# A decoder layer: up products of the experts on rounded parts, bias rows loaded per tile, weight rounding moved into the first round, last stage normalised by ScalarE

**Profile.** One profiled execution on the slowest core, in us unless ns is written; L12 is line 12 of the kernel. 1 busy time (PEld: TensorE's weight loads), 2 busy tenths in 40 slices (PEclk: granted clock), 3 DMA queues, 4 the chain that ended last, 5 costly groups with the idle time before them and its releaser, 6 DMA issues.

```text
span 1502.6 us, 27935 instructions
## 1 busy us (share of the span) xinstructions
PE 1295.6 (86%) x8082; PEld 858.6 (57%) x8159; DVE 1049.4 (70%) x3195; ACT 671.8 (45%) x1771; POOL 678.0 (45%) x933
## 2 busy tenths in 40 slices
PE   4489899899899899899899898842999999999980
PEld 2266576576576576576576565442566665666650
DVE  5778767767767767767767767687566666666656
ACT  1166656656656656656656656522112112121210
POOL 2135425425425424524534524305466666666654
PEclk9689999999999999999999999965999999999995
DMA  4300000000000001001001000463132222322327
GB/s 158 99 2 15 29 29 15 29 29 15 29 30 15 29 9 35 29 2 43 29 1 43 2 1 30 163 230 120 36 49 45 46 48 43 49 43 48 47 41 227
DMA packets 58268, 74.46 MB, mean 50 GB/s; under 512 B 9104, under 2 KB 45456, under 8 KB 57776
## 3 DMA queue, kind: packets, MB, share of 16 engines
q1 hardware_dynamic: 42096, 54.21, 10.7%
q0 software_dynamic: 16064, 18.93, 7.8%
HBM read 51.06 MB, written 22.05 MB: 49 GB/s over the span
## 4 chain that ended last, share of the span: by engine, by line
PE 65%; DVE 17%; ACT 8%; issue 7%; DMA 2%; POOL 1%; SPq 0%; DVEq 0%; POOLq 0%; ACTq 0%
PE PS L700 16%; PE PS L633 10%; PE PS L723 7%; PE PS L617 7%; PE PS L544 6%; ACT arena L790 5%; PE PS L607 4%; DVE arena L987 3%; PE PS L534 2%; ACT w3L L766 2%; PE PS L479 2%; PE PS L714 2%; PE PS L505 2%; PE PS L471 2%; DVE w3H L996 1%
## 5 line engine op out<-in xcount | busy, mean ns | idle before, releaser
L1371 POOL TENSOR_SCALAR arena<-arena 128x512 f32<-128x512 f32 (+3 forms) x512 | 277.3, 546 | 414.4 <-DVE arena L992 411.1
L790 ACT ACTIVATE arena<-arena 128x512 f32<-128x512 f32 (+3 forms) x512 | 285.4, 558 | 158.4 <-DVE arena L987 154.3
L700 PE MATMUL PS<-arena 128*128 x572 | 271.3, 597 | 0.7 <-DVE arena L1240 0.7
L987 DVE CUSTOM_DVE_ANT_0 arena<-PS,cst 128x512 f32<-128x512 f32 (+3 forms) x512 | 243.6, 476 | 9.9 <-PE PS L607 9.8
L617 PE MATMUL PS<-cst,arena 128*128 128x128 f32 x1280 | 224.7, 288 | 19.1 <-ACT arena L809 10.5
L607 PE MATMUL PS<-w3L 64*128 64x512 f32 (+3 forms) x1536 | 190.2, 353 | 12.5 <-DVE arena L987 12.1
L617 PEld LDWEIGHTS PS<-cst,arena 128*128 128x128 f32 x1280 | 142.2, 143 | 101.1 <-issue 47.1
L871 ACT ACTIVATE hTH<-PS 128x512 fp32r<-128x512 f32 x71 | 42.4, 597 | 323.8 <-PE PS L714 323.8
L1410 POOL DMA_INDIRECT sum_rows<-arena,scatter_l x71 | 114.7, 1616 | 116.3 <-DVE arena L1264 110.1
L633 PE MATMUL PS<-arena 128*64 128x512 f32 (+3 forms) x1024 | 154.8, 443 | 8.9 <-DVE w3L L902 8.1
L809 ACT ACTIVATE arena<-PS 128x512 f32<-128x512 f32 (+3 forms) x256 | 110.2, 430 | 112.6 <-PE PS L617 112.6
(11 more groups left out here) (158 smaller groups left out, 2146.9 us busy)
## 6 DMA issues: line engine op xcount, KB each, us to landing
arena<-in_xT SPq DMA_DIRECT2D x8, 512.0 KB, 3.7
arena<-in_cT SPq DMA_DIRECT2D x8, 512.0 KB, 4.7
arena<-in_x SPq DMA_DIRECT2D x8, 512.0 KB, 3.9
x_rows<-arena SPq DMA_DIRECT2D x8, 512.0 KB, 3.0
sum_rows<-arena SPq DMA_DIRECT2D x8, 512.0 KB, 4.1
arena<-in_W3T SPq DMA_DIRECT2D x1, 4096.0 KB, 15.4
arena<-in_W1T SPq DMA_DIRECT2D x4, 1024.0 KB, 18.7
arena<-in_b SPq DMA_DIRECT2D x2, 2048.0 KB, 10.8
```

The lines of the kernel that those rows point to most:

```text
L700: last = mm(PS[:, bank + h, :], xgT[:, h, k * P:(k + 1) * P], w_e[:, k * FF:(k + 1) * FF], start=k == 0, stop=k == DC - 1)
L790: A(prob[:, b, 0:n], prob[:, b, 0:n], ACT.Exp, bias=smin[:, b:b + 1], scale=-1.0, accum_out=ssum[:, b:b + 1]).then_inc(a_e, 1)
L987: V.tensor_tensor_reduce(prob[:, b, 0:n], PS[:, score_bank(r, u), 0:n], cst[:, C_MASK + SEQ - n:C_MASK + SEQ], 1.0, 3.0 * FAR, ALU.add, AL ...
L1371: G.tensor_scalar(prob[:, b, 0:n], prob[:, b, 0:n], sinv[:, b:b + 1], 1.0, ALU.mult, ALU.mult).then_inc(g_n, 1)
```

**Timings so far.**

| stretch (us) | PE busy | DVE busy | ACT busy | POOL busy | granted PE clock | DMA share |
|---|---|---|---|---|---|---|
| 40 to 70, end of the prologue | 12.48 of 30 | 22.86 | 5.53 | 4.11 | 0.61 | 0.41 |
| 110 to 250, rounds | 131.54 of 140 | 104.98 | 89.94 | 60.53 | 1.00 | 0.07 |
| 980 to 1000, epilogue | 13.22 of 20 | 18.06 | 8.76 | 1.21 | 0.77 | 0.41 |
| 1100 to 1400, tile loop | 299.26 of 300 | 192.15 | 58.64 | 187.55 | 1.00 | 0.29 |
| 1480 to 1503, last stage | 0.00 of 23 | 15.73 | 0.00 | 9.61 | 0.50 | 0.62 |

**Reference program.**

```python
# x, ctx: (8, 512, 256); 16 heads; 8 experts, 2 per token
def attn(x):        # linear attention, 16 heads of 16
    q, k, v = x @ Wq + bq, x @ Wk + bk, x @ Wv + bv
    q, k = elu(q) + 1, elu(k) + 1
    return merge(q @ (k.T @ v)) @ Wp + bp                   # per head
def xattn(x, c):    # 16 heads of 64, causal; r = round to fp8 e4m3
    q = r(x) @ r(W_Q) + b_Q; k = r(c) @ r(W_K) + b_K; v = r(c) @ r(W_V) + b_V
    return softmax(mask(q @ k.T / 8)) @ v @ W_O + b_O       # per head
def moe(x):         # dense in the reference; the two chosen experts count
    w, e = softmax_top2(x @ Wg.T)
    h = silu(x @ W1[e].T + b1[e]) * (x @ W2[e].T + b2[e])   # 256 -> 512
    return sum(w * (h @ W3[e].T + b3[e]))                   # 512 -> 256
x = layernorm(x + attn(x))
x = layernorm(x + xattn(x, ctx))
x = layernorm(x + moe(x))
```

**Modification.**

- Tile loop: both up products take three fp32r products of a rounded part and a rest (six matmuls of 512 columns in place of two in fp32); the down product takes four fp32 matmuls of 256 columns in place of twelve in fp32r. ScalarE makes the rounded part of the rows, DVE the rest.
- The bias rows of both up products are loaded for each tile (two broadcasts, 512 KB together) by the sync queue, where all experts' biases lay in SBUF. A row and its two gates lie in one row of 258 numbers, so there is one gather per tile, into one of four row buffers; DVE picks the gate.
- Routing: both up matrices are rounded and split in place of the down matrix. ScalarE and DVE split the first; for the second TensorE subtracts (identity and negated identity) and ScalarE copies. Four of the eight rests on DVE stand behind the lists, and so does the table of experts ahead of the last wait. GpSimd makes five of eight parts of a list chunk, ScalarE three.
- Start: only half of the K and Q weights is rounded ahead of round 0; the other halves, all V weights and the split of the output weights lie in round 0 as DVE and ScalarE steps. The loads are reordered, and the additions of GpSimd in the prologue go to DVE.
- Last stage: ScalarE normalises with a scale and a shift; each partition holds two neighbouring rows (2 KB pieces).

```diff
-        w1_sb, w2_sb = view(1, NE * DC * FF), view(1, NE * DC * FF)
+        w1H = sb("w1H", [P, NE * DC * FF], F32R)
+        w2H = sb("w2H", [P, NE * DC * FF], F32R)
+        w1L, w2L = (sb(name, [P, NE * DC * FF], F32R) for name in ("w1L", "w2L"))
...
+ROUND_STEPS = {2: (2, 0), 3: (2, 1), 4: (2, 2), 5: (2, 3), 6: (3, 0), 7: (3, 1), 8: (3, 2), 9: (3, 3),
+               10: (4, 0), 12: (4, 1), 14: (4, 2), 16: (4, 3), 17: (4, 4), 18: (5, 0), 19: (5, 1), 20: (5, 2), 21: (5, 3)}
+WO_HIGH, WO_REST = {27: 0, 30: 1}, {35: 0, 43: 1}
...
+            sp.wait_ge(r_tab, 1)
+            for n in range(MOE_TILES):
+                if n >= 2:
+                    sp.wait_ge(m_vb, n - 1)
+                e = sp.value_load(expert[0:1, n:n + 1], min_val=0, max_val=NE - 1)
+                sp.dma_start(b1_t[:, n % 2, :], b1[ds(e * FF, FF)].partition_broadcast(P)).then_inc(s_b[n % 2], 16)
+                sp.dma_start(b2_t[:, n % 2, :], b2[ds(e * FF, FF)].partition_broadcast(P)).then_inc(s_b[n % 2], 16)
...
-                sp.dma_start(xx[:, i % DEPTH], sum_d[a:a + n, :].rearrange("(a p) d -> p a d", p=P)).then_inc(c_in[i % DEPTH], 16)
+                sp.dma_start(xx[:, i % DEPTH], sum_d[a:a + n, :].rearrange("(p a) d -> p a d", p=P)).then_inc(c_in[i % DEPTH], 16)
...
+            def w2_rest(e):
+                pe.wait_ge(r_w2h, e + 1)
+                for n in range(2):
+                    half = 2 * e + n
+                    part = slice(half * FF, (half + 1) * FF)
+                    if half >= 3:
+                        pe.wait_ge(r_w2l, half - 2)
+                    bank = PS[:, REST_BANKS[half % 3], :]
+                    mm(bank, ident, w2_raw[:, part], start=True, stop=False)
+                    mm(bank, neg_ident[:, :], w2H[:, part], start=False, stop=True).then_inc(p_w2, 1)
...
-            def up(e, h, bank, w, done):
+            def up(e, h, bank, w_high, w_low, done):
+                wH, wL = (w[:, ds(e * (DC * FF), DC * FF)] for w in (w_high, w_low))
                 for k in range(DC):
-                    last = mm(PS[:, bank + h, :], xgT[:, h, k * P:(k + 1) * P], w_e[:, k * FF:(k + 1) * FF],
-                              start=k == 0, stop=k == DC - 1)
+                    for n, (x_part, w_part) in enumerate(((xgTH, wH), (xgTH, wL), (xgTL, wH))):
+                        last = mm(PS[:, bank + h, :], x_part[:, h, k * P:(k + 1) * P], w_part[:, k * FF:(k + 1) * FF],
+                                  start=k == 0 and n == 0, stop=k == DC - 1 and n == 2)
...
             def down(e, s, nth, h, bank_read, value):
                 pe.wait_ge(bank_read, value)
-                pe.wait_ge(m_hl, at(s, 1, 1))
+                pe.wait_ge(m_hs, at(s, 1, 1))
+                w_e = w3_sb[:, ds(e * (FC * DIM), FC * DIM)]
                 for f in range(FC):
-                    for n, (h_part, w_part) in enumerate(((hTH, wH), (hTH, wL), (hTL, wH))):
-                        last = mm(PS[:, 6, 0:DIM], h_part[:, f * P:(f + 1) * P], w_part[:, f * DIM:(f + 1) * DIM],
-                                  start=f == 0 and n == 0, stop=f == FC - 1 and n == 2)
+                    last = mm(PS[:, 6, 0:DIM], hT[:, f * P:(f + 1) * P], w_e[:, f * DIM:(f + 1) * DIM],
+                              start=f == 0, stop=f == FC - 1)
...
+            def rest_w2(e):
+                for half in (2 * e, 2 * e + 1):
+                    act.wait_ge(p_w2, half + 1)
+                    A(w2L[:, half * FF:(half + 1) * FF], PS[:, REST_BANKS[half % 3], :], ACT.Copy).then_inc(r_w2l, 1)
...
+                for m in range(POOL_HOT, HOT):
+                    A(code_hot[:, c % 2, m, LIST_COLS:], tile_hot[:, c % 2, m], ACT.Copy, scale=float((c * HOT + m) % ROWTILES))
...
+            def tokens_high(s, nth, h):
+                act.wait_ge(m_xt, at(s, 1, 1))
+                A(xgTH[:, h, :], PS[:, 0, 0:DIM], ACT.Copy).then_inc(m_xh, 1)
...
+            def tokens_rest(s, nth, h):
+                ve.wait_ge(m_xh, at(s, 1, 1))
+                V.tensor_tensor(xgTL[:, h, :], PS[:, 0, 0:DIM], xgTH[:, h, :].bitcast(F32), ALU.subtract).then_inc(m_xs, 1)
...
             def gate_bias(s, nth, h):
-                e = expert_of(s)
+                ve.wait_ge(s_b[h], at(nth, 32, 32))
                 ve.wait_ge(m_g, at(s, 1, 1))
-                V.tensor_tensor(g_s[:, h, :], PS[:, 1 + h, :], b1_b[:, ds(e * FF, FF)], ALU.add).then_inc(m_gb, 1)
+                V.tensor_tensor(g_s[:, h, :], PS[:, 1 + h, :], b1_t[:, h, :], ALU.add).then_inc(m_gb, 1)
...
-            def hidden_rest(s, nth, h):
-                ve.wait_ge(m_hs, at(s, 1, 1))
-                V.tensor_tensor(hTL[:, :], PS[:, 5, :], hTH[:, :].bitcast(F32), ALU.subtract).then_inc(m_hl, 1)
...
                 ve.wait_ge(c_rs, i + 1)
-                    V.tensor_scalar(oo[:, i % STORES, t, :], xx[:, h, t, :], mv4[:, h, t, 0:1], rstd4[:, h, t:t + 1], ALU.subtract, ALU.mult)\
-                     .then_inc(c_o, 1)
+                V.scalar_tensor_tensor(shift4[:, i % DEPTH], mv4[:, i % DEPTH, :, 0], -1.0, rstd4[:, i % DEPTH], ALU.mult, ALU.mult)\
+                 .then_inc(c_sh, 1)
```

More of the change, by code:

```diff
@@ L103 @@
              + [(2 * TT * p + n, job, p + 2) for p in range(PAIRS - 2) for n, job in ((3, "K"), (6, "Q"))])
+TABLE_FIRST = [(9 if job == ("V", 1) else n, *job) for n, *job in TABLE_OWN for job in [tuple(job)]]
 TABLE_TAIL = [(3, "wo", 0), (4, "wo", 1), (6, "wo", 2), (8, "wo", 3), (15, "x2T", 0), (18, "x2T", 1), (21, "gate", 0)]
@@ L116, in __init__ @@
         self.tail_norm, self.ahead_norm = norms, norms + (1 if tail else 0)
-        self.table = sorted(TABLE_OWN * own + TABLE_TAIL * tail + TABLE_NEXT * ahead)
+        first = own and not tail
+        self.table = sorted((TABLE_FIRST if first else TABLE_OWN) * own + TABLE_TAIL * tail + TABLE_NEXT * ahead)
     def number(self, job, k=0):
@@ L160 @@
 PRODUCTS = NB * PER_ROUND
+PROLOGUE = ([("kv", t) for t in range(TT)] + [("q", 0), ("q", 1), ("vTk", 0), ("vTkWp", 0), ("y", 0), ("y", 1),
+                                               ("K", 0), ("x1T", 0), ("x1T", 1), ("Q", 0)])
+V0_SLOT = 7
+WEIGHT_PARTS = (("K", 0), ("Q", 0), ("V", 0), ("K", 1), ("Q", 1), ("V", 1))
+ROUND_STEPS = {2: (2, 0), 3: (2, 1), 4: (2, 2), 5: (2, 3), 6: (3, 0), 7: (3, 1), 8: (3, 2), 9: (3, 3),
+               10: (4, 0), 12: (4, 1), 14: (4, 2), 16: (4, 3), 17: (4, 4), 18: (5, 0), 19: (5, 1), 20: (5, 2), 21: (5, 3)}
+WO_HIGH, WO_REST = {27: 0, 30: 1}, {35: 0, 43: 1}
 PRODUCT_BANKS = (7, 3)
+REST_BANKS = (4, 5, 6)
 def bank_of(number):
@@ L350, in decoder_kernel @@
         ds = bass.ds
-        N_WRAW = 12
-        raw_w = [(w, wt, k, n) for w, wt in ((WK, wK), (WQ, wQ), (WV, wV)) for k in range(DC) for n in range(2)]
+        raw_of, rounded_of = dict(K=WK, Q=WQ, V=WV), dict(K=wK, Q=wQ, V=wV)
         @block.sync
         def _(sp):
-            sp.dma_start(cst[:, :], consts).then_inc(s_const, 16)
             def load_transposed(i):
@@ L369, in _ @@
[L369 to L373, removed]
-            load_rows(0)
[L375 to L380, removed]
+            load_raw(0)
@@ L518, in proj_k @@
                     pe.wait_ge(g_cq, at(r.i, 1, 2))
+                if r.i == 0 and p == PAIRS // 2:
+                    pe.wait_ge(s_wcvt, 4)
                 for k in range(DC):
@@ L525, in proj_q @@
                     wait_read(pe, r.number("x1T", 1))
+                if r.i == 0 and p == PAIRS // 2:
+                    pe.wait_ge(s_wscaled, 2)
                 for k in range(DC):
@@ L531, in proj_v @@
                 B7 = PS[:, bank_of(r.number("V", p)), :]
+                if r.i == -1:
+                    pe.wait_ge(s_wcvt, 3)
+                if r.i == 0 and p == PAIRS // 2:
+                    pe.wait_ge(s_wcvt, 6)
                 for t in range(TT):
@@ L644, in run @@
                         product(r, job, k)
+                    if r.i == 0 and u + 1 == V0_SLOT:
+                        product(prologue(), "V", 0)
                     transposes(r, u + 1)
@@ L649, in run @@
                         product(r, job, k)
-            pe.wait_ge(s_wq, 16 * 2)
-            for _, job, k in prologue().table:
+            for job, k in PROLOGUE:
                 if (job, k) == ("kv", 0):
-                    pe.wait_ge(s_wlin, 16 * 6)
+                    pe.wait_ge(s_wkv, 16 * 2)
+                elif (job, k) == ("q", 0):
+                    pe.wait_ge(s_wq, 16 * 2)
+                elif job == "vTkWp":
+                    pe.wait_ge(s_wp, 16 * 2)
+                elif (job, k) == ("K", 0):
+                    pe.wait_ge(s_wcvt, 1)
                 elif (job, k) == ("x1T", 0):
                     pe.wait_ge(s_cb, 3)
-                elif (job, k) == ("K", 0):
-                    pe.wait_ge(s_wo, 16 * 6)
                     pe.wait_ge(s_const, 16)
+                elif (job, k) == ("Q", 0):
                     pe.wait_ge(s_wscaled, 1)
-                    pe.wait_ge(s_wcvt, N_WRAW)
                 product(prologue(), job, k)
-            for u in range(0, LOOK, 2):
```

(167 more changed lines are left out.)

396 lines of the change are left out of this document (226 added, 170 removed).

**Outcome.** Change in run time: -4.1%.

The changed kernel takes 1444.38 us (median of 4 runs, 1442.78 to 1446.95), against 1506.25 us for the kernel before in the same session (4 runs). The ratio is 0.9589, with a 95% interval of 0.9565 to 0.9614: 62 us faster, inside the range of 1424 to 1482 and 9 us under the likeliest time. The profiled spans are 1502.6 and 1442.6 us, 60.0 us apart.

| stretch, from and to | before (us) | after (us) | difference |
|---|---|---|---|
| start to the first transposed probabilities | 79.1 | 51.5 | -27.5 |
| from there to the last product of probabilities and values | 891.5 | 903.9 | +12.4 |
| from there to the first gathered rows transposed (epilogue, routing) | 78.9 | 69.7 | -9.1 |
| first rows to the first hidden rows transposed | 9.4 | 8.5 | -0.9 |
| tile loop, to the landing of the last scatter | 407.6 | 380.2 | -27.4 |

What follows compares the result with a forecast made beforehand. TensorE was taken to bound both long stages, DVE the start and routing. From 1507 us, 26 (loop), 17 (start), 9 (routing) and 5 (last stage) came off, giving 1450, put at 1453 for bias-load waits; range 1424 to 1482.

Steps and rivals of the forecast that it cites:

- three of four stage sums: Whole kernel: savings of 26 us in the tile loop, 17 at the start, 9 in the routing, 5 in the last stage.
- the loop's 5.33 us: Tile loop: 5.33 us a tile, saving 0.36 us on each of 71 tiles, 26 us in all.
- the start's 26: Start: half the rounding, the output weights' rest and some load wait leave the chain, about 26 us earlier.
- the routing's 9: Routing: some 13 us come off, four late rests put 4.5 back, 9 us saved.
- The 3 us added for tiles that wait for their bias loads: Tile loop: some tiles may wait for new bias loads, so the sum of 1450 us was put at 1453.
- Three terms of that sum: Tile loop, per tile: up products save 0.75 us, the down product loses 0.14, its late start costs about 0.25.
- the new late start: Tile loop: the down product, gated by a token copy that now follows a ScalarE copy, may start about 0.25 us late.
- The case for a slower kernel: Tile loop: bias loads delay scatter landings; at 6.3 us a tile it loses 43 us, ending at 1519; chance slower 0.03.
- given back in the rounds (forecast 9): Round 0: DVE is already three quarters busy, so the moved work gives 9 us back, leaving 17 saved.
- the half: Start: rounding holds 23 us of the 90 us chain, and half of it leaves.
- the forecast's 0.9 us each: Routing: the list comparison takes 1.64 us where GpSimd still runs and would fall towards 0.9.
- the four late rests: Routing: four of eight weight rests go behind the lists and put 4.5 us back.

**Why the prediction was right.**

The forecast was 1453 us and the time is 1444.4. The main cause of the gain, a shorter tile loop bounded by TensorE's matmuls, was named, and three of four stage sums were near. Several terms inside them were off and cancelled, so that the loop's 5.33 us, the start's 26 and the routing's 9 were met in part by luck. The 3 us added for tiles that wait for their bias loads were not needed: in the steady loop TensorE was busy all the time.

1. **Loop: the matmul counts set the period.** The forecast gave 5.33 us a tile, where the kernel before took 5.695; the changed kernel has 5.33, so 70 periods save about 25.6 us of the 62. With the old matmul counts put back into the changed loop, all else kept, the period rose to 5.53 us and the time to 1457.3 us. With the down product freed from its wait on the next tile's rows the period was 5.15. Products alone, with no late start on either side, are thus 5.53 and 5.15: 0.38 us a tile, 27 us over the loop. The Trainium skill, in "FP8 and Floating Point Precision", section "TensorE Precision Notes", says that true FP32 takes four passes through the array. This trace comes near it, with 0.86 us for an fp32 matmul of 512 columns against 0.23 (1.38 / 6) for an fp32r one, 3.7 times. Three fp32r products thus cost less than one fp32 product, 1.38 us against 1.72 for an up product.

2. **Three terms of that sum were mis-sized, and the errors cancelled.** The up products were to save 0.75 us; they save 0.68 (1.38 in place of 1.72, twice). The down product was to lose 0.14, counted from 1.58 us for twelve fp32r matmuls. But 0.15 of those 1.58 was a late start already: the same twelve take 1.43 us when the next tile's rows, for which the down product waits, are ready earlier. That was measured in the changed loop with the old matmuls, and in one tile of the kernel before. So the down product loses 0.30 (1.73 - 1.43). And the new late start was to cost 0.25 us; it costs 0.17, nearly what the old one did. The step that failed was to read a product's length off the chain as pure matmul time, though a wait for DVE lay in front of it. The 0.30 us are also a price that the change pays: over 70 tiles they come, by estimate, to 21 us. Whether the down product would be better left as twelve fp32r matmuls, with DVE's subtraction of 0.69 us, was not tried.

3. **The bias loads did not become a bound.** The case for a slower kernel was that 512 KB per tile delay each scatter's landing until the next scatter waits. The landing's median went from 3.8 to 4.0 us in the steady loop while the DMA share there went from 0.28 to 0.72, and PE was busy for 290.00 of 290 us. Four of 54 scatters there waited for the one before, 8.8 us together, off PE's path.

4. **Start: 27.5 us won (forecast 26), 12.4 given back in the rounds (forecast 9).** The forecast let half of 23 us of weight rounding leave the chain ahead of round 0, together with the split-off rest of the output weights and some of the wait for the first load. These terms do not reach its own 26: half of the rounding is 11.5 us, that rest 2.3, the whole load wait 9.1. What failed is the half. Rounding on that chain fell from 23.1 us to 2.9; that rest left it, the wait for the first load fell from 9.1 to 5.7, and 10 us of the first sequence's projections came onto it. Most of the give-back lies in round 0: from the first transposed probabilities to round 1's first output product it took 118.8 us in place of 107.5. With four weight parts copied in one step in place of rounded in four, it took 112.7. So the moved rounding, with the granted clock that goes with it (0.69 of the full clock in the first 20 us, 0.86 without it), is 6.1 of the 11.3 us, or 4.4 by the quickest of the kernels that keep it. The forecast spoke of DVE's load alone. What the other 5 us are stays open.

5. **Routing: 9.1 us won (forecast 9).** The forecast took some 13 us off, by fewer weight rests on DVE ahead of the gates, quicker lists and an expert table moved into a wait, and put 4.5 back for the four rests moved behind the lists. Ahead of the gates 4.0 us were won: the rests there, 9.07 us before and 4.62 now, no longer lie on the chain, which goes through ScalarE's rounding (3.90 us) and TensorE. From the gates to the first list comparison 2.5 us were won, where the table's four operations (2.0 us) are gone. The eight list comparisons gained 2.6 us, where the forecast's 0.9 us each would have given 5.2. They fell to 1.27 us, because GpSimd's multiplication beside them, with five eighths of the elements, still took 1.71 us of 2.08; that is read from the trace and was not tried. And the four late rests (4.63 us) put nothing back: the stretch behind the comparisons is 11.5 us in both kernels. The rests end at 1025.0, when the first tile's gather has only just landed, and five list operations and one gather per tile are gone there. So the gains were forecast some 4 us too high, 2.6 of them in the lists, and the late rests 4.5 too dear.

6. **Last stage: 7.4 us won (forecast 5).** The forecast took DVE's normalising, 0.62 us a group, off and let the transfers limit what is left. From the last scatter's landing to the issue of the last store 3.9 us were won (30.1 to 26.2). With normalising back on DVE and the 2 KB pieces kept, that stretch took 29.3 us, so about 3 us are ScalarE's and the pieces are worth at most 0.8. That the transfers bound it afterwards was right: the chain waits for stores from the eighth group on, and the DMA engines move 300 GB/s where they moved 240. The other 3.5 us were not in the forecast. They lie behind the last store's issue, nearly all in a wait at the program's end, where SyncE waits for TensorE's queue: 3.5 us before, 0.2 now, 1.4 with normalising on DVE. Its cause is open.

**What to carry to other kernels.**

Count matmuls in the records of the trace, but take a product's length from a place where everything that it waits for was ready long before: a product that starts on a late semaphore carries that wait in its own row, and it will carry a different one after the change. Ask too whether the wait is needed: here the down product waited for the next tile's rows only as a sign that its bank was free, and waiting for the row that last read the bank took the kernel from 1444.4 to 1429.5 us. An fp32 product may be cheaper as three fp32r products of a rounded part and a rest: here 1.38 us against 1.72 for two matmuls of 512 columns, and 1.43 against 1.73 for four of 256. The price is the split: here the split of the rows, on ScalarE and then DVE, cost TensorE 0.17 us a tile as long as the down product waited for it. Work moved out of an idle prologue into a busy loop is not free even if the engine that takes it shows room on average: 11 of 27 us were lost again in the first round.

**What the runs showed of the hardware.**

- A down product of four fp32 matmuls of 256 columns took 1.73 us without a wait for the next tile's rows and 1.90 with it. The hidden rows, which it loads as weights, were ready 0.87 us before the first load (1205.36 and 1206.23); the load stood behind the same wait as the matmul.
- GpSimd's multiplication of 365 elements per partition took 1.71 us, of 584 elements 2.08: 63% of the work for 82% of the time. The DVE comparison that overlaps it took 0.77 us when GpSimd was idle (the first of eight), 1.27 beside the shorter one and 1.64 beside the longer one; in both kernels it ends 0.61 us after GpSimd's operation (1001.66 and 1001.05 us; 1024.07 and 1023.46). The Trainium skill, in "SBUF — State Buffer", section "Who interferes with whom", says that a DVE tensor_tensor with both inputs in SBUF contends with GpSimd's reads; the three durations agree with that.
- A gather of 128 rows issued behind the first bias loads landed in 8.18 us; the median in the loop, which has bias loads too, is 3.0. No run tells what made the difference.
